# An attention stage with r in split products, k and v read out of PSUM, and two sums added by DMA

## The chip, the core and the metric

The kernel runs on one core of one Trainium2 chip. The metric is the device time of one execution in microseconds; lower is better. TensorE (PE) multiplies matrices into PSUM, VectorE (DVE) and ScalarE (ACT) work elementwise on SBUF and PSUM, GpSimd (POOL) and SyncE (SP) issue transfers. Each engine takes its own instructions strictly in the order in which they are written, and waits on semaphores.

## The reference, cut to what matters

```python
h = layernorm(x) * (1 + ca) + sa                  # x: 8 batches x 1024 tokens x 512 channels
xx = shifted by one token(h)
xk, xv, xr = (h * mix + xx * (1 - mix) for mix in (mix_k, mix_v, mix_r))
k, v, sr = xk @ Wk.T, xv @ Wv.T, sigmoid(xr @ Wr.T)
# per token, per channel, with w = -exp(time_decay), u = time_first, running maximum pp:
#   y  = (e1 * aa + e2 * v) / (e1 * bb + e2)      # e1 = exp(pp - q), e2 = exp(u + k - q)
#   aa, bb = e1' * aa + e2' * v, e1' * bb + e2'   # the states, the maximum taken along
x = x + ga * ((sr * y) @ Wo.T)
x = x + gb * ffn(layernorm(x) * (1 + cb) + sb)    # two matrices 512x4096 and 4096x512
```

ga, ca, sa and so on come from a small product of c with wmod. All data are F32.

## The kernel before, in words

`attention` handles the 16 steps of 512 tokens, two per batch (`h` = 0 and 1); `ffn` comes behind it and is not touched by the change. Channels lie on partitions, 4 tiles of 128; a step is done in two halves (`p` = 0 and 1, channel tiles 2p and 2p+1), counted on by `u`, two per step. All engines run the same loop over batches (`over_batches`), each with its own order of the calls, written out by hand; step s+1 is prepared, and step s-1 projected, while step s is computed.

**Preparing a step.** SP loads x into `xin` (`load_x`, L209). DVE takes statistics (`stats`, L669, `aggregate`), ACT normalises in place (`rstd_of`, `normalise`, L316; `neg_mean_rstd` on DVE between them), PE transposes into the PSUM tile `misc` (`transposes`, L505, two channel tiles at a time), ACT applies the modulation into `hT` (`modulate`, L328; it waits for DVE's `shift`, which sets the token in front). For m = k, v, r: ACT forms h * mix into `whole` (`mixprods`, L346), DVE adds the shifted part (`add_shifted`, L707). For k and v the sum is then split into a rounded part `mix_hi` (`mix_leading` on ACT, L356) and the rest `mix_lo` (`mix_rest` on DVE, L714).

**Projections.** `project` computes one half of k, v or r: 2 tiles x 4 contraction tiles. For m < SPLIT these are three products in F32R (hi x hi, hi x lo, lo x hi; L523 to L525), 24 matmuls of 512 columns; for r, 8 matmuls in plain F32 (L528), which the trace shows as 16 records. Each of k, v and r has one PSUM tile of two banks (`proj[m]`), so the next half's product waits until the last one is taken out.

**The recurrence.** ACT copies k and v out of PSUM (`evacuate_kv`, L366) and r through Relu and Exp (`evacuate_r`, L375, L377). DVE: `running_max` (two scans, L734, and a subtraction, L738), ACT: `state_weights` (L385 to L393) and `output_weight` (L402, L405), DVE: `denominator_states` (scans, L745), `weighted_values` (L751), `weighted_output` (L764), `denominator` (an addition, L768), `numerator_states` (scans, L757), `full_denominator` (L773, which waits for r's exponential), `numerator` (an addition, L779); ACT: `log_den` and `inverse` (L410, L415); DVE: `output` (L787) into `yT`.

**Output.** `out_project` (L546) multiplies `yT` of the step before by `wo_ga`, plain F32, in two halves of two token tiles, into `misc`, which it shares with the transposes. DVE adds the residual (`residual`, L802), SP stores (L223) and loads the next `xres` (L220). Once per batch DVE multiplies Wo by the gate (`gate_projection`, L794).

PE's order in a step is: two transposes of s+1, k of half 1, two transposes, v and r of half 1, half an output projection of s-1, k of half 0 of s+1, the other half, v and r of half 0. GpSimd issues nothing in this stage.

## Time and profile before

| | us |
|---|---|
| median of 3 runs | 1646.84 (1646.61 to 1646.99) |
| the profiled execution | 1645.78 |
| its span, first to last instruction | 1644.0 |
| busy in the span: PE, DVE, ACT, POOL | 1580.9, 1076.0, 917.8, 8.3 |
| transfers | 93.6 MB, all issued by SP; 16% of the DMA engines' time |

The span is cut by the profiler into 40 slices of 41 us. The attention stage fills the first 21 or so, the FFN the rest; in the first PE and DVE are both nearly full, in the second only PE. A matmul's record is longer than its distance to the next one, because matmuls overlap, so PE is read from start to start. The rows further down are read in the same way: a time in the trace's order gives an operation's true cost on its engine as the distance to the next start.

### The profile page before, as it was taken

Reading aid. Unit: us, or ns where it says so; the run is one execution under the profiler, and the core shown is the slowest. Engines: PE = TensorE matmul, PEld = TensorE weight load, DVE = VectorE, ACT = ScalarE, POOL = GpSimd, SP = SyncE. Lnnn points to the kernel's source line nnn. Section 1 sums busy time; section 2 is a strip of 40 time slices with the busy share of each in tenths; the row PEclk is TensorE's granted clock in tenths of the full one; section 3 lists DMA queues with packets and bytes.
Section 4 is the critical chain, followed back from the end, with each engine's and each line's share of the span. In section 5 each row is a group of like instructions: output and inputs, shape, how many; then the busy total and the mean of one; then the engine's idle time right before and its main releaser. Section 6 shows DMA issues by size and latency. Waiting matters only on the chain. (4 is left out here: it accounts for less than half of the span.)

```text
span 1644.0 us, 17248 instructions
## 1 busy us (share of the span) xinstructions
PE 1580.9 (96%) x6085; PEld 1113.7 (68%) x6085; DVE 1076.0 (65%) x1409; ACT 917.8 (56%) x1251; POOL 8.3 (1%) x14
## 2 busy tenths in 40 slices
PE   5989999999999999999999599999999999999997
PEld 3655666566665666565663488888888888888886
DVE  4899999999999999999894643232323332333336
ACT  4787887878878888888862562232323232222221
POOL 0000000000000000000000000000000000000000
PEclk9999999999999999999999799999999999999999
DMA  7001221112211122111311401010000000000212
GB/s 282 26 8 52 84 77 56 53 51 83 77 33 58 69 83 77 32 51 51 109 52 71 159 26 52 1 50 2 26 26 26 27 26 26 26 26 3 87 51 102
DMA packets 48277, 93.62 MB, mean 57 GB/s; under 512 B 3892, under 2 KB 3912, under 8 KB 48224
## 3 DMA queue, kind: packets, MB, share of 16 engines
q1 hardware_dynamic: 48224, 92.88, 16.3%
q8 instruction: 37, 0.61, 0.2%
q14 instruction: 16, 0.13, 0.0%
HBM read 71.87 MB, written 21.00 MB: 56 GB/s over the span
## 5 line engine op out<-in xcount | busy, mean ns | idle before, releaser
L1083 ACT ACTIVATE h_raw<-up 128x512 f32<-128x512 f32 x128 | 76.5, 597 | 470.0 <-PE up L1175 469.3
L1244 DVE TENSOR_TENSOR h_lo<-h_raw,h_hi 128x512 fp32r<-128x512 f32 x128 | 88.4, 692 | 242.3 <-ACT h_hi L1088 242.3
L528 PE MATMUL proj<-whole,wT 128*128 128x512 f32 x512 | 225.0, 593 | 2.0 <-DVE whole L707 2.0
L1254 DVE TENSOR_TENSOR y<-down,y 128x512 f32<-128x512 f32 x128 | 88.3, 691 | 211.7 <-PE down L1193 211.7
L546 PE MATMUL misc<-wo_ga,yT 128*128 128x512 f32 x512 | 225.1, 593 | 1.4 <-DVE wo_ga L794 1.4
L523 PE MATMUL proj<-mix_hi,wT_hi 128*128 128x512 f32 x512 | 215.5, 421 | 6.8 <-DVE mix_lo L714 6.8
L1173 PE MATMUL up<-xT_hi,w_hi 128*128 128x512 f32 x512 | 201.0, 393 | 5.1 <-issue 3.8
L524 PE MATMUL proj<-mix_lo,wT_hi 128*128 128x512 f32 x512 | 203.1, 397 | 0.0
L525 PE MATMUL proj<-mix_hi,wT_lo 128*128 128x512 f32 x512 | 203.1, 397 | 0.0
L1191 PE MATMUL down<-w_hi,h_hi 128*128 128x512 f32 x512 | 199.5, 390 | 0.9 <-ACT h_raw L1115 0.9
L1175 PE MATMUL up<-xT_hi,w_lo 128*128 128x512 f32 x512 | 200.1, 391 | 0.0
L1174 PE MATMUL up<-xT_lo,w_hi 128*128 128x512 f32 x512 | 199.9, 391 | 0.0
L1193 PE MATMUL down<-w_hi,h_lo 128*128 128x512 f32 x512 | 199.4, 389 | 0.0
L1192 PE MATMUL down<-w_lo,h_hi 128*128 128x512 f32 x512 | 199.4, 389 | 0.0
L546 PEld LDWEIGHTS misc<-wo_ga,yT 128*128 128x128 f32 x512 | 96.6, 190 | 119.0 <-issue 115.1
L528 PEld LDWEIGHTS proj<-whole,wT 128*128 128x128 f32 x512 | 97.2, 190 | 112.3 <-issue 107.0
L707 DVE SCALAR_TENSOR_TENSOR whole<-hT,one_less_mix,whole 128x512 f32<-128x512 f32 x192 | 134.9, 746 | 11.9 <-ACT whole L346 11.8
L346 ACT ACTIVATE whole<-hT,chan 128x512 f32<-128x512 f32 x192 | 123.9, 711 | 2.5 <-DVE mix_lo L714 2.5
L523 PEld LDWEIGHTS proj<-mix_hi,wT_hi 128*128 128x128 f32 x512 | 96.8, 189 | 39.9 <-DVE mix_lo L714 12.9
L1173 PEld LDWEIGHTS up<-xT_hi,w_hi 128*128 128x128 f32 x512 | 96.5, 189 | 27.3 <-issue 4.4
L524 PEld LDWEIGHTS proj<-mix_lo,wT_hi 128*128 128x128 f32 x512 | 96.9, 189 | 25.6 <-issue 4.8
L525 PEld LDWEIGHTS proj<-mix_hi,wT_lo 128*128 128x128 f32 x512 | 96.5, 189 | 23.5
(123 smaller groups left out, 2207.9 us busy)
## 6 DMA issues: line engine op xcount, KB each, us to landing
xin<-in_x SPq DMA_DIRECT2D x16, 1024.0 KB, 5.4
xres<-in_x SPq DMA_DIRECT2D x16, 1024.0 KB, 7.4
ffn_wraw<-in_w SPq DMA_DIRECT2D x16, 1024.0 KB, 5.4
out<-xres SPq DMA_DIRECT2D x15, 1024.0 KB, 4.7
x<-out SPq DMA_DIRECT2D x4, 1024.0 KB, 7.3
out<-y SPq DMA_DIRECT2D x16, 256.0 KB, 2.0
y<-out SPq DMA_DIRECT2D x3, 1024.0 KB, 12.0
whole<-in_wmod SPq DMA_DIRECT2D x1, 2048.0 KB, 14.5
```

The lines of the kernel that those rows point to most:

```text
L523: nc.tensor.matmul(proj[m][:, i], hi, mix_hi[:, m, c], start=(c == 0), stop=False)
L524: nc.tensor.matmul(proj[m][:, i], hi, mix_lo[:, m, c], start=False, stop=False)
L525: last = nc.tensor.matmul(proj[m][:, i], lo, mix_hi[:, m, c], start=False, stop=(c == CT - 1))
L528: last = nc.tensor.matmul(proj[m][:, i], per["wT"][:, m - SPLIT, c, d * P:(d + 1) * P], mix[m][:, c], start=(c == 0), stop=(c == CT - 1))
L546: last = nc.tensor.matmul(misc[:, t % 2], yT[:, h, c, t * P:(t + 1) * P], wo_ga[:, c], start=(c == 0), stop=(c == CT - 1))
L707: nc.vector.scalar_tensor_tensor(out=mix[m][:, c], in0=hT[:, c, 0:ST], scalar=per["one_less_mix"][:, m, c:c + 1], in1=mix[m][:, c], op0=AL ...
L1173: nc.tensor.matmul(up[:, f], hi, xT_hi[:, c, ts], start=(c == 0), stop=False)
L1174: nc.tensor.matmul(up[:, f], hi, xT_lo[:, c, ts], start=False, stop=False)
L1175: last = nc.tensor.matmul(up[:, f], lo, xT_hi[:, c, ts], start=False, stop=(c == CT - 1))
L1191: nc.tensor.matmul(down[:, t], hi, w2_hi[:, q, f], start=(f == 0), stop=False)
L1192: nc.tensor.matmul(down[:, t], hi, w2_lo[:, q, f], start=False, stop=False)
L1193: last = nc.tensor.matmul(down[:, t], lo, w2_hi[:, q, f], start=False, stop=(f == FT - 1))
```

## The change

r becomes the third split projection (`SPLIT = 3`): its sum gets `mix_hi` and `mix_lo` like k's and v's, and its weights a rounded part and a rest. `mix_lo` takes the place of `whole`, so that the three sums, their rests and the new r buffers fit. k and v are no longer copied out: the scans, the subtraction and the two products with v read `proj[0]` and `proj[1]`, and PE's next k waits for `kp_ready`, its next v for `n2_ready` and `e2v_ready`. The two additions of the recurrence (`denominator`, `numerator`) become transfers that GpSimd issues (`add_states`): 128 x 2 x 512 F32 from `state` added to `gw` and to `num`, which have two buffers. On PE both transposes and k of half 1 move ahead of r of half 0, behind v of half 0; the transposes of a step are done one step sooner. The orders on ACT and DVE change with it, and on DVE the gate product stands at the end of the even step. Where only buffer names or an index `q` change, lines are left out, as are the blank ones.

```diff
@@ -43,7 +43,7 @@
 ...
-SPLIT = 2
+SPLIT = 3
 ...
@@ -72,19 +72,18 @@
 ...
         mix_hi = sb("mix_hi", [P, SPLIT, CT, ST], F32R)
-        mix_lo = sb("mix_lo", [P, SPLIT, CT, ST], F32R)
-        whole = sb("whole", [P, 2, CT, ST])
-        mix = [whole[:, 0], whole[:, 1], whole[:, 1]]
+        whole_at = nc.sbuf_base
+        whole = sb("whole", [P, SPLIT, CT, ST])
+        mix_lo = nc.alloc_sbuf_tensor_at("mix_lo", [P, SPLIT, CT, ST], F32R, offset=whole_at)
+        mix = [whole[:, 0], whole[:, 1], whole[:, 2]]
 ...
-        k_bufs = sb("k_bufs", [P, 2, 2, ST])
-        kb, kp = k_bufs[:, 0], k_bufs[:, 1]
-        vb = sb("vb", [P, 2, 2, ST])
-        r_bufs = sb("r_bufs", [P, 2, 2, ST])
-        er = r_bufs[:, 0]
+        kp_er = sb("kp_er", [P, 2, 2, ST])
+        kp, er = kp_er[:, 0], kp_er[:, 1]
+        num = sb("num", [P, 2, 2, ST])
+        gw = sb("out_weight", [P, 2, 2, ST])
 ...
-        gw = sb("out_weight", [P, 2, ST])
 ...
@@ -291,6 +288,23 @@
 ...
                                pattern=[[-1, P]], channel_multiplier=1).then_inc(ident_ready, 1)
+            def add_states(u, p, q, old):
+                st = state[:, p]
+                if old:
+                    pool.wait_ge(den_added, u * 16)
+                pool.wait_ge(n2_ready, u + 1)
+                pool.wait_ge(den_state, u * 2 + 2)
+                pool.dma_start(gw[:, q], st[:, 2, :, 0:ST], accum_op=ALU.add).then_inc(den_added, 16)
+                if old:
+                    pool.wait_ge(num_added, u * 16)
+                pool.wait_ge(num_state, u * 2 + 2)
+                pool.dma_start(num[:, q], st[:, 1, :, 0:ST], accum_op=ALU.add).then_inc(num_added, 16)
+            for u in range(B * 4):
+                add_states(u, u % 2, u % 2, u > 0)
         @block.scalar
         def _(act):
 ...
@@ -331,40 +345,19 @@
 ...
-                if m == 0 and old:
 ...
+                if old:
 ...
+                    act.wait_ge(in_psum[m], s * 2)
 ...
-            def evacuate_kv(u, q, m, old):
 ...
-                nc.scalar.activation(kb if m == 0 else vb[:, q], proj[m][:], ACT.Copy
-                                     ).then_inc(k_ready if m == 0 else v_ready, 1)
 ...
@@ -392,27 +385,27 @@
 ...
-            def output_weight(u, p, old):
+            def output_weight(u, p, q, old):
                 if old:
 ...
-                    act.wait_ge(y_ready, u)
+                    act.wait_ge(y_ready, u - 1)
 ...
@@ -452,40 +444,30 @@
                     nb = b + h
                     behind = not (first and h == 0)
                     if ahead:
-                        modulate(s + 1, nb, range(0, 2), False)
+                        modulate(s + 1, nb, range(CT), False)
+                        mixprods(s + 1, 0, range(CT), True)
                     evacuate_r(u, behind)
                     if ahead:
-                        mixprods(s + 1, 0, range(0, 2), True)
-                    log_den(u)
-                    evacuate_kv(u + 1, 1, 0, True)
-                    if ahead:
-                        modulate(s + 1, nb, range(2, 4), False)
-                    inverse(u)
-                    if ahead:
-                        mixprods(s + 1, 0, range(2, 4), True)
+                        mix_leading(s + 1, 0)
+                    log_den(u, 0)
+                    inverse(u, 0)
                     state_weights(u + 1, 1)
-                    if ahead:
-                        mix_leading(s + 1, 0, True)
-                    evacuate_kv(u + 1, 1, 1, behind)
+                    output_weight(u + 1, 1, 1, behind)
                     if ahead:
                         mixprods(s + 1, 1, range(CT), True)
-                    output_weight(u + 1, 1, True)
-                    if ahead:
-                        mix_leading(s + 1, 1, True)
                     if not last:
                         rstd_of(s + 2)
+                        normalise(s + 2, h)
                     evacuate_r(u + 1, True)
                     if ahead:
-                        evacuate_kv(u + 2, 0, 0, True)
+                        mix_leading(s + 1, 1)
+                    log_den(u + 1, 1)
+                    inverse(u + 1, 1)
+                    if ahead:
                         mixprods(s + 1, 2, range(CT), True)
-                    log_den(u + 1)
-                    if not last:
-                        normalise(s + 2, h)
-                    inverse(u + 1)
-                    if ahead:
                         state_weights(u + 2, 0)
-                        evacuate_kv(u + 2, 0, 1, True)
-                        output_weight(u + 2, 0, True)
+                        mix_leading(s + 1, 2)
+                        output_weight(u + 2, 0, 0, True)
 ...
@@ -500,7 +482,7 @@
 ...
-                        pe.wait_ge(res_ready, s * 4 - 9 + c)
+                        pe.wait_ge(res_ready, s * 4 - 8)
 ...
@@ -514,7 +496,9 @@
 ...
-                        pe.wait_ge((k_ready, v_ready, r_taken)[m], u)
+                        pe.wait_ge((kp_ready, n2_ready, r_taken)[m], u)
+                        if m == MV:
+                            pe.wait_ge(e2v_ready, u)
 ...
@@ -603,12 +587,16 @@
 ...
-            pe.wait_ge(wt_lo_ready, 8)
+            pe.wait_ge(wt_lo_ready, 12)
             project(0, 0, 0, 0, range(0, 1), False)
 ...
-            pe.wait_ge(wt_even, 4)
-            pe.wait_ge(wt_odd, 4)
+            pe.wait_ge(wt_even, 2)
+            pe.wait_ge(wt_odd, 2)
+            pe.wait_ge(hT_ready, 4)
+            transposes(1, 1, range(0, 2), False)
+            project(0, 0, 1, 1, range(0, 1), True)
+            transposes(1, 1, range(2, 4), False)
             project(0, 0, 0, 0, range(2, 3), False)
 ...
@@ -616,19 +604,8 @@
 ...
-                    if ahead:
-                        if first:
-                            pe.wait_ge(hT_ready, s * 4 + 4)
-                        if first and h == 1:
-                            pe.wait_ge(gates_taken, 3)
-                        transposes(s + 1, 1 - h, range(0, 2), not first)
-                    project(s, h, 1, u + 1, range(0, 1), True)
-                    if ahead:
-                        transposes(s + 1, 1 - h, range(2, 4), not first)
+                    behind = not (first and h == 0)
                     project(s, h, 1, u + 1, range(1, 3), True)
-                    behind = not (first and h == 0)
                     if behind:
                         out_project(s - 1, b - 1 + h, 1 - h, range(0, 2), ahead)
                     else:
@@ -638,17 +615,28 @@
                     if behind:
                         out_project(s - 1, b - 1 + h, 1 - h, range(2, 4), ahead)
                     if ahead:
-                        project(s + 1, 1 - h, 0, u + 2, range(1, 3), True)
+                        project(s + 1, 1 - h, 0, u + 2, range(1, 2), True)
+                    if not last:
+                        if first and h == 0:
+                            pe.wait_ge(gates_taken, 3)
+                        transposes(s + 2, h, range(0, 2), behind)
+                    if ahead:
+                        project(s + 1, 1 - h, 1, u + 3, range(0, 1), True)
+                    if not last:
+                        transposes(s + 2, h, range(2, 4), True)
+                    if ahead:
+                        project(s + 1, 1 - h, 0, u + 2, range(2, 3), True)
 ...
@@ -726,16 +714,16 @@
 ...
-                dve.wait_ge(k_ready, u + 1)
+                dve.wait_ge(in_psum[0], u + 1)
 ...
                     nc.vector.tensor_tensor_scan(st[:, 0, i, 1:ST + 1], per["w"][:, c:c + 1].to_broadcast([P, ST]),
-                                                 kb[:, i], st[:, 0, i, 0:1], ALU.add, ALU.max
+                                                 proj[0][:, i], st[:, 0, i, 0:1], ALU.add, ALU.max
                                                  ).then_inc(max_ready, 1)
                 dve.wait_ge(max_ready, u * 2 + 2)
-                nc.vector.tensor_tensor(kp[:], kb[:], st[:, 0, :, 0:ST], ALU.subtract).then_inc(kp_ready, 1)
+                nc.vector.tensor_tensor(kp[:], proj[0][:], st[:, 0, :, 0:ST], ALU.subtract).then_inc(kp_ready, 1)
 ...
@@ -746,9 +734,11 @@
 ...
-                dve.wait_ge(v_ready, u + 1)
 ...
-                nc.vector.tensor_tensor(ha[:], ha[:], vb[:, q], ALU.mult).then_inc(e2v_ready, 1)
+                nc.vector.tensor_tensor(ha[:], ha[:], proj[1][:], ALU.mult).then_inc(e2v_ready, 1)
+                dve.wait_ge(gw_ready, u + 1)
+                nc.vector.tensor_tensor(num[:, q], gw[:, q], proj[1][:], ALU.mult).then_inc(n2_ready, 1)
 ...
@@ -757,34 +747,19 @@
 ...
-            def denominator(u, p):
-                dve.wait_ge(n2_ready, u + 1)
-                nc.vector.tensor_tensor(gw[:], gw[:], state[:, p, 2, :, 0:ST], ALU.add).then_inc(den_ready, 1)
 ...
-                dve.wait_ge(den_ready, u + 1)
-                nc.vector.scalar_tensor_tensor(out=gw[:], in0=er, scalar=1.0, in1=gw[:], op0=ALU.add,
+                dve.wait_ge(den_added, u * 16 + 16)
+                nc.vector.scalar_tensor_tensor(out=gw[:, q], in0=er, scalar=1.0, in1=gw[:, q], op0=ALU.add,
                                                op1=ALU.mult).then_inc(full_den_ready, 1)
-            def numerator(u, p, q):
-                dve.wait_ge(n2_ready, u + 1)
-                dve.wait_ge(num_state, u * 2 + 2)
-                nc.vector.tensor_tensor(vb[:, q], vb[:, q], state[:, p, 1, :, 0:ST], ALU.add).then_inc(num_ready, 1)
 ...
-                dve.wait_ge(num_ready, u + 1)
+                dve.wait_ge(num_added, u * 16 + 16)
                 dve.wait_ge(inv_ready, u + 1)
-                nc.vector.tensor_tensor(yT[:, h, 2 * p:2 * p + 2], vb[:, q], gw[:], ALU.mult).then_inc(y_ready, 1)
+                nc.vector.tensor_tensor(yT[:, h, 2 * p:2 * p + 2], num[:, q], gw[:, q], ALU.mult).then_inc(y_ready, 1)
 ...
@@ -860,6 +835,7 @@
 ...
             aggregate()
+            mix_rest(0, 2, (0, 2))
 ...
@@ -885,64 +861,51 @@
 ...
-                    if not last:
-                        stats(s + 2, h, b * 16 + 32, range(0, 3), True)
                     denominator_states(u, 0)
                     weighted_values(u, 0)
+                    numerator_states(u, 0)
+                    if ahead:
+                        add_shifted(s + 1, 0, range(CT))
                     if not last:
-                        stats(s + 2, h, b * 16 + 32, range(3, TT_), True)
-                    weighted_output(u, 0)
-                    denominator(u, 0)
-                    numerator_states(u, 0)
-                    full_denominator(u)
+                        stats(s + 2, h, b * 16 + 32, range(0, 2), True)
+                    full_denominator(u, 0)
                     state_start(u + 1, 1, h)
-                    numerator(u, 0, 0)
                     running_max(u + 1, 1)
-                    if h == 1:
+                    if ahead:
+                        mix_rest(s + 1, 0, (0, 2))
+                    output(u, 0, 0, h, s, not first)
+                    if first and h == 1:
                         gate_projection(b)
-                    if ahead:
-                        add_shifted(s + 1, 0, range(0, 2))
-                    output(u, 0, 0, h, s, not first)
-                    if ahead:
-                        add_shifted(s + 1, 0, range(2, 4))
                     if not last:
+                        stats(s + 2, h, b * 16 + 32, range(2, TT_), True)
                         dve.wait_ge(bn_ready, s * 4 + 12)
                     denominator_states(u + 1, 1)
                     if not last:
                         aggregate()
-                    if ahead:
-                        mix_rest(s + 1, 0, (0,))
                     weighted_values(u + 1, 1)
-                    if ahead:
-                        mix_rest(s + 1, 0, (2,))
+                    if not last:
+                        neg_mean_rstd(s + 2, True)
                     numerator_states(u + 1, 1)
-                    if ahead:
-                        add_shifted(s + 1, 1, range(CT))
                     if behind:
                         residual(s - 1, range(0, 2))
                     if ahead:
+                        add_shifted(s + 1, 1, range(CT))
+                    full_denominator(u + 1, 1)
+                    if ahead:
+                        state_start(u + 2, 0, 1 - h)
+                        running_max(u + 2, 0)
                         mix_rest(s + 1, 1, (0, 2))
-                    if not last:
-                        neg_mean_rstd(s + 2, True)
-                    weighted_output(u + 1, 1)
-                    if ahead:
-                        state_start(u + 2, 0, 1 - h)
-                        add_shifted(s + 1, 2, range(0, 1))
-                    denominator(u + 1, 1)
-                    if ahead:
-                        add_shifted(s + 1, 2, range(1, 2))
-                    full_denominator(u + 1)
-                    if ahead:
-                        add_shifted(s + 1, 2, range(2, 4))
-                    numerator(u + 1, 1, 1)
-                    if ahead:
-                        running_max(u + 2, 0)
-                    output(u + 1, 1, 1, h, s, not first)
                     if behind:
                         residual(s - 1, range(2, 4))
                     else:
                         gates()
+                    if ahead:
+                        add_shifted(s + 1, 2, range(CT))
+                    output(u + 1, 1, 1, h, s, not first)
+                    if ahead:
+                        mix_rest(s + 1, 2, (0, 2))
+                    if h == 0 and not first:
+                        gate_projection(b)
             over_batches(dve, batch)

```

## Rows read from the trace of the kernel before

**Rows 1.** The page: the span of the profiled execution.

```profile
span 1644.0 us, 17248 instructions
```

**Rows 2.** Windows by stage: columns in the first line; one batch of steps.

```profile
core 0: us, PE busy (x) PEld busy (x) DVE busy (x) ACT busy (x) POOL busy (x), PEclk, DMA share, GB/s
...
274.00:378.00 104.00, 103.30 (x352) 63.38 (x352) 99.40 (x126) 86.06 (x113) 0.00 (x0) 1.00 0.18 62
```

**Rows 3.** SyncE's queue in time: start us, length us, line, transfer.

```profile
324.16 0.40 SPq L223 DMA_DIRECT2D out<-xres  x1
...
387.46 0.37 SPq L209 DMA_DIRECT2D xin<-in_x  x1
...
428.32 0.40 SPq L223 DMA_DIRECT2D out<-xres  x1
```

**Rows 4.** TensorE in time: start us, us, line, tiles, count; steps at 400 and 452.

```profile
399.55 7.03 PE L546 MATMUL misc<-wo_ga,yT 128*128 128x512 f32 x16
...
412.01 7.03 PE L546 MATMUL misc<-wo_ga,yT 128*128 128x512 f32 x16
...
424.48 7.03 PE L528 MATMUL proj<-whole,wT 128*128 128x512 f32 x16
...
431.35 1.04 PE L505 MATMUL misc<-ident,xin 128*128 128x128 f32 x8
432.14 0.48 PE L523 MATMUL proj<-mix_hi,wT_hi 128*128 128x512 f32 x1
...
437.82 1.04 PE L505 MATMUL misc<-ident,xin 128*128 128x128 f32 x8
...
458.88 0.50 PE L523 MATMUL proj<-mix_hi,wT_hi 128*128 128x512 f32 x1 [0.68 <-DVE mix_lo L714]
```

**Rows 5.** VectorE in time, columns as before: consecutive operations of a step.

```profile
405.84 2.46 DVE L757 TENSOR_TENSOR_SCAN state<-state_bufs,state 128x512 f32<-128x512 f32 x2
408.21 2.72 DVE L707 SCALAR_TENSOR_TENSOR whole<-hT,one_less_mix,whole 128x512 f32<-128x512 f32 x4
410.84 1.29 DVE L802 TENSOR_TENSOR xres<-misc,xres 128x512 f32<-128x512 f32 x2
412.04 2.36 DVE L714 TENSOR_TENSOR mix_lo<-whole,mix_hi 128x1024 fp32r<-128x1024 f32 x2
414.31 0.16 DVE L682 SCALAR_TENSOR_TENSOR nmr<-mv,rstd 128x4 f32<-128x4 f32 x1
...
422.25 2.46 DVE L734 TENSOR_TENSOR_SCAN state<-w,state,k_bufs 128x512 f32<-128x512 f32 x2
...
425.88 1.22 DVE L787 TENSOR_TENSOR yT<-vb,out_weight 128x1024 f32<-128x1024 f32 x1
427.01 1.28 DVE L802 TENSOR_TENSOR xres<-misc,xres 128x512 f32<-128x512 f32 x2
```

**Rows 6.** Groups by line: busy us, mean ns of one; idle time before.

```profile
L768 DVE TENSOR_TENSOR out_weight<-out_weight,state 128x1024 f32<-128x1024 f32 x32 | 39.1, 1223 | 0.6
...
L707 DVE SCALAR_TENSOR_TENSOR whole<-hT,one_less_mix,whole 128x512 f32<-128x512 f32 x192 | 134.9, 746 | 11.9 <-ACT whole L346 11.8
...
L375 ACT ACTIVATE r_bufs<-proj,r_floor 128x1024 f32<-128x1024 f32 x32 | 35.3, 1103 | 0.0
...
L802 DVE TENSOR_TENSOR xres<-misc,xres 128x512 f32<-128x512 f32 x64 | 41.3, 685 | 11.8 <-PE misc L546 11.8
...
L794 DVE TENSOR_TENSOR wo_ga<-wT,gate 128x512 f32<-128x512 f32 x32 | 19.9, 685 | 0.0
```

**Rows 7.** DMA issues: transfer, count, KB each, median us from issue to landing.

```profile
xin<-in_x SPq DMA_DIRECT2D x16, 1024.0 KB, 5.4
xres<-in_x SPq DMA_DIRECT2D x16, 1024.0 KB, 7.4
...
out<-y SPq DMA_DIRECT2D x16, 256.0 KB, 2.0
...
y<-out SPq DMA_DIRECT2D x3, 1024.0 KB, 12.0
```

More of the change, by code:

```diff
@@ L94, in attention @@
         chan_rows = state_bufs[0:5 * CT, 0, 0, 0:P]
[L95 to L96 removed]
+        w_raw = [t[:].rearrange("p a b c -> p (a b) c") for t in (gw, num, kp_er)] + [wo_ga[:]]
+        wmod1 = whole[:, 0:2].rearrange("p m c t -> p (m c t)").rearrange("p (k n) -> p k n", k=CT)
         wmod_ga = yT[:, 1]
@@ L650, in _ @@
                 last.then_inc(mod2_rows_in_psum, 1)
-            pe.wait_ge(v_ready, STEPS * 2)
+            pe.wait_ge(n2_ready, STEPS * 2)
+            pe.wait_ge(e2v_ready, STEPS * 2)
             pe.wait_ge(mod2_rows_ready, 2)
```

56 lines of the change are left out of this document (18 added, 38 removed).

## The prediction

> **What bounds the kernel now.** I read the page's first lines for the span [rows 1], then the windows by stage. Between 170 and 794 us the attention stage repeats itself; one batch (two steps of 512 tokens) is one window of 104 us, and six such windows read alike [rows 2]: PE is busy 103.3 us, DVE 99.4, ACT 86.0. So PE and DVE are both nearly full, and a change that relieves only one of them wins little. The FFN, which follows, is not touched. The store of each even step leaves SP at 324.16, 428.32 and so on [rows 3], so a batch costs 104.2 us, and there are seven from the first step's output projection to that of the last step but one.
>
> PE's timeline in one step [rows 4] gives its pieces, from start to start. One r unit (8 plain F32 matmuls, shown as 16 records) is 6.87 us (424.48 to 431.35), four transposes with their switch 0.79 and k behind them 5.68. Half an output projection with a k unit behind it is 12.46 us, and the next such pair 12.47: the half is also 8 F32 matmuls, so 6.87, which leaves 5.60 for k (24 matmuls in three split products). The step adds up to 4 x 6.87 + 4 x 5.60 + 2 x 0.87 = 51.6 us, twice that 103.2: PE does nothing else, and the missing 1.0 us of the batch is where the gate product makes PE wait for mix_lo (0.68 us shown at 458.88) [rows 4].
>
> **The change, part by part.** Notation: step s has half 0 and half 1 (pairs of channel tiles), each with a k, a v and an r unit on PE; T is two transposes of a later step, O half an output projection.
>
> *PE.* r in three split products is the same instruction sequence as k: 5.60 in place of 6.87 [rows 4], 2 x 1.27 = 2.5 us less per step. The order becomes v1, r1, O, k0', O, v0', T, k1', T, r0' (a prime is the next step): the same switches, so PE needs 6 x 5.60 + 2 x 6.87 + 2 x 0.87 = 49.1 us per step.
>
> *DVE.* Per step it loses four 1024-element additions (L768, and L779 of the same shape), 1.14 each from start to start (425.88 to 427.01) [rows 5], mean 1.22 [rows 6], and gains one mix_rest for r, two subtractions, 2.27 (412.04 to 414.31) [rows 5]. That is -2.3 us per step, 94.8 of busy time per batch in place of 99.4: about 46.3 us for a step and 48.7 for the one that also holds the gate product (19.9 us over 8 batches [rows 6]).
>
> *ACT.* Four evacuations of k and v fall (1.0 each), two mix_hi of about the same length for r come in. ACT has 18 us per batch to spare [rows 2]; it counts only where DVE waits for it.
>
> *Operands in PSUM.* Per step DVE now reads PSUM in two k subtractions, four scans and four products with v. The page has a DVE addition out of PSUM (L802) and one out of SBUF of the same shape (L794): both 685 ns [rows 6]. A scan out of PSUM it does not have. I take 0 for all ten; the upper bound is the 0.06 us between L802 and the slowest other 512-element form (L707, 746 ns), 0.6 us a step or 7 us over the stage; below 0 there is nothing, since the scans' 1.23 us don't hang on where k lies. The Trainium skill, "VectorE: DVE Perf Modes", in the table of cycles beside its perf modes, gives PSUM to SBUF 120 cycles of fixed cost and SBUF to SBUF 58. By that (an estimate from its figures) ten reads would cost 0.65 us a step, the upper bound here; L802 against L794 does not bear it out.
>
> *The accumulating DMAs.* The trace has no transfer issued by POOL in this stage and none that adds, so their time L, from n2_ready (or num_state) to the semaphore, has to be bounded. Each moves 512 KB, and must read the target too, so 1 MB read. The lower end is 2.0 us, the 256 KB store; the upper 12.0, the 1 MB loads that queue behind others (y<-out). I take 5.4, the 1 MB load (xin) where the queues are empty, and 7.4, the 1 MB load that runs behind another (xres), where they are not [rows 7]. They are not empty in half 0: SP's load of xin waits for the transposes that now end a step, so it and xres are issued some 3 us into the next step (today 387.46, also in mid-step [rows 3]), just ahead of half 0's denominator sum at 5 us. Half 1's sum, at 26 us, has no large load beside it.
> Behind each sum DVE stands still in full_denominator with its whole queue. What is placed between n2 and full_denominator, in starts from [rows 5]: in half 0 numerator scans 2.37, add_shifted 2.63, two statistics 1.2 = 6.2 us; in half 1 the small op with a wait of 0.4 for rstd (ACT's own queue), 2.37, residual 1.20, 2.63 = 6.7 us. So 5.4 in half 1 is hidden, 7.4 in half 0 is 1.2 too long. The numerator sums have over 10 us until output() and cost nothing. On POOL nothing else waits.
>
> *What is late next.* I laid out one step with these durations. The tightest loop runs through three engines. DVE from half 0's full_denominator to the end of mix_rest of v: 1.14 + 0.1 + running max 3.63 + 2.27 + output 1.13 + 1.2 + scans 2.4 + 0.3 + two products 2.28 + 0.5 + 2.37 + 1.20 + 2.63 + 1.14 + 0.1 + 3.63 + 2.27 = 28.3 us [rows 5]. Then PE: v0', T, k1', T, r0' = 3 x 5.60 + 2 x 0.87, with the start and the drain 19.0 [rows 4]. Then ACT: the Relu out of PSUM 1.10 and an Exp of like length, with two semaphores 2.4 [rows 6], and DVE's next full_denominator. Sum 49.7 us, 0.6 over PE's own work: PE will wait before v0' for mix_lo. (The moved T waits for ACT's modulate, and that for DVE's shift at the head of the next step: 2 us ahead in my layout, just in time in the gate step.)
> The second loop is DVE alone: 46.3 + 0.4 = 46.7, in the gate step 49.1, plus what L exceeds its cover. With 7.4 in half 0 the gate step takes 49.1 + 1.2 = 50.3, the other (47.9) stays under 49.7. A batch: 49.7 + 50.3 = 100.0 in place of 104.2, -4.2, times seven -29 us.
>
> *Ends.* Before the first projection, r's weights need four subtractions more on DVE (0.6 to 0.7 each, as L802) and r's mix_rest (2.3) stands ahead of the first running max, while r0 no longer fills PE's time there. Some of it overlaps: +4 us, between 0 and 8.
>
> *Sum.* The profiled execution took 1645.78 us (span 1644.0 [rows 1]). 1645.8 - 29 + 4 = 1620.5. The median of the runs is 1.06 above the profiled one: **1622**. The unknowns of this case alone (ends 0 to 8, PSUM reads 0 to 7, half 0's L from 6 to 8) give 1614 to 1637.
>
> **The rivals.**
> A. *PE alone sets the pace*: the ACT link of the loop is shorter or the sums take under 6 us, and DVE keeps ahead. 2 x 49.1 = 98.2 per batch, -42 + 4: 1609, or 1605 if the ends cost nothing. For it: PE is at 99% today with a DVE just as full. Against: the loop of 49.7. Chance 0.17.
> B. *The sums become the bound (slower).* If an accumulating transfer takes 9 us in half 1 and 10 in half 0, full_denominator waits 2.3 and 3.8 us: DVE's own loop is 46.7 + 6.1 = 52.8, in the gate step 55.2, 108.0 a batch, +27 + 4: 1678. It decides from about 7.5 us in half 1 with 9.2 in half 0; at the far end, 12.0, it gives some 1750. For it: nothing in the trace bounds an adding DMA, and the loads already show 7.4 and 12.0 for 1 MB [rows 7]. Against: that those had other large transfers in front. The Trainium skill, "DMA: Bandwidth & Descriptors", section "Anatomy of one DMA", fits 2.0 us + bytes / 436 GB/s to a POOL transfer, so 3.2 us here (an estimate); by it both sums would be hidden and A or the forecast would hold. No run here shows it. Chance 0.15, and 0.02 for other losses of like size.
> C. *Half way*: 7.4 in half 1 and 9 in half 0. Then 49.7 + 0.7 and 49.1 + 2.8 + 0.7, 103.0 a batch, -8 + 4: 1643. Chance 0.16, of which 0.06 within 0.2%.
> D. *The split r is not shorter*: a unit would stay at 6.87 and PE's step at 51.6, time about as before. k's own rows speak plainly against it; it is within the 0.02 above.
>
> **How the numbers follow.** Forecast 0.50, A 0.17, C 0.16, B and like losses 0.17. A measurement of this kernel can tell about 0.2% (3.3 us) from no change. Faster: 0.50 + 0.17 + 0.10 = 0.77; same 0.06; slower 0.17. The range for 8 in 10 goes from A without cost at the ends, 1605, past C to the first part of B, 1655.
>
> **What would show it.** A batch by SP's stores: 100 us (A 98.2, B over 104). r units on PE at 5.60, and no 16-record F32 group but O. DVE's idle time ahead of full_denominator: under 0.5 us in half 1 and 1 to 2 in half 0 where the sums are as I take them, 2 to 4 in both under B, and then released by the DMA; PE waiting for mix_lo ahead of v0', about 0.6 us a step. The k scans and v products out of PSUM at 1.23 and 1.22 us, as before. Half 0's denominator sum landing later than half 1's would show the loads in its way. I am wrong if the sums take over 7.5 us in half 1, or if the first step costs much over 8 us.

## The result and the profile after

| kernel | median, us | profiled execution, us (span) | ratio to before, 95% interval |
|---|---|---|---|
| before | 1646.89 (1644.26 to 1647.23, 6 runs) | 1645.78 (1644.0) | |
| changed | 1655.72 (1653.54 to 1661.30, 6 runs) | 1654.68 (1652.9) | 1.0061 [1.0042, 1.008] |

The forecast was 1622, between 1605 and 1655, faster with 0.77. The changed kernel is slower by 0.6% and lies just outside the range.

I follow the path of the prediction. First the windows: one step each, from the start of an output projection to the next; columns as in [rows 2].

```profile
403.30:453.10 49.80, 49.30 (x193) 34.65 (x192) 45.11 (x60) 38.43 (x50) 4.86 (x4) 1.00 0.43 105
453.10:508.30 55.20, 51.15 (x193) 35.71 (x192) 50.26 (x63) 45.18 (x60) 4.83 (x4) 0.97 0.42 100
508.30:558.10 49.80, 49.31 (x193) 34.64 (x192) 45.40 (x60) 38.40 (x50) 4.87 (x4) 1.00 0.43 105
558.10:614.20 56.10, 52.35 (x194) 36.69 (x193) 49.96 (x63) 45.21 (x60) 4.86 (x4) 0.94 0.41 98
```

Every second step takes 49.8 us, what the forecast's loop gave (49.7). The step between them takes 53.6 in the first full batch and 55.2 to 56.1 in the next four; in the sixth, where no load stands beside the sum, it takes 49.85. O0 to O15 are the first halves of the output projections, counted from the first. From O1 to O13 (six batches) a batch is 104.1 us on average, before 104.2:

```profile
194.94 7.03 PE L530 MATMUL misc<-wo_ga,yT 128*128 128x512 f32 x16
819.74 7.03 PE L530 MATMUL misc<-wo_ga,yT 128*128 128x512 f32 x16
```

So within the repeating stage the change won nothing, where 100.0 was forecast. The granted clock is under 1.00 in the last four of the long steps; before it was 1.00 in this stage [rows 2].

Why the long step is long is in three queues. SP's and POOL's transfers in time (start, length of the issue), an odd and an even step; under them the issue-to-landing time of the two denominator sums (L298) at 438.45 and 489.58:

```profile
436.71 0.37 SPq L206 DMA_DIRECT2D xin<-in_x  x1
437.35 0.37 SPq L217 DMA_DIRECT2D xres<-in_x  x1
491.90 0.37 SPq L206 DMA_DIRECT2D xin<-in_x  x1
492.55 1.09 SPq L217 DMA_DIRECT2D xres<-in_x  x1
438.45 1.21 POOL L298 DMA_DIRECT2D out_weight<-state  x1 [21.89 <-DVE num L741]
448.57 1.22 POOL L303 DMA_DIRECT2D num<-state  x1 [8.91 <-issue]
489.58 1.21 POOL L298 DMA_DIRECT2D out_weight<-state  x1 [19.29 <-DVE num L741]
out_weight<-state POOLq DMA_DIRECT2D x1, 512.0 KB, 9.8
out_weight<-state POOLq DMA_DIRECT2D x1, 512.0 KB, 5.6
```

In the odd step both 1 MB loads of SP stand 1 to 2 us ahead of half 0's sum, and it lands after 9.8 us; in the even step the sum is 2.3 us ahead of them and lands after 5.6. (Odd is `h` = 1, the step behind the gate product: there DVE comes to the sum later against PE, whose transposes release SP's loads.) Over the stage (170 to 820 us) the medians are, for comparison with [rows 7], sums 5.1 and 5.0, and xres 10.1 in place of 7.4:

```profile
xres<-in_x SPq DMA_DIRECT2D x13, 1024.0 KB, 10.1
out_weight<-state POOLq DMA_DIRECT2D x25, 512.0 KB, 5.1
num<-state POOLq DMA_DIRECT2D x25, 512.0 KB, 5.0
```

What the late sum does in the odd step, on ACT (r's exponential, L370; the second row is the even step's), DVE (full_denominator, L753) and PE (v0', L507 to L509):

```profile
443.29 1.15 ACT L370 ACTIVATE kp_er<-kp_er,r_floor 128x1024 f32<-128x1024 f32 x1
498.47 1.15 ACT L370 ACTIVATE kp_er<-kp_er,r_floor 128x1024 f32<-128x1024 f32 x1
448.26 1.22 DVE L753 SCALAR_TENSOR_TENSOR out_weight<-kp_er,out_weight 128x1024 f32<-128x1024 f32 x1 [4.21 <-DMA out_weight<-state]
466.51 7.13 PE L530 MATMUL misc<-wo_ga,yT 128*128 128x512 f32 x16 [0.74 <-DVE xres L777]
476.95 0.51 PE L507 MATMUL proj<-mix_hi,wT_hi 128*128 128x512 f32 x1 [3.31 <-DVE mix_lo L702]
477.52 0.39 PE L509 MATMUL proj<-mix_hi,wT_lo 128*128 128x512 f32 x1
478.94 0.63 PE L508 MATMUL proj<-mix_lo,wT_hi 128*128 128x512 f32 x1
```

full_denominator needs r's exponential (443.29 + 1.15 = 444.4) and the sum (438.45 + 9.8 = 448.25). It starts 3.8 us behind the exponential, and PE stands 3.31 + 0.74 us in that step: 49.8 + 3.8 = 53.6, the shortest of the long steps. In the even step the exponential ends at 499.6, 10.0 behind the sum's issue, and the sum's 5.6 are hidden. In the longer ones of the odd steps the matmuls behind the wait have records of 0.63 us in place of 0.39 for a while: the lower of the two clock levels (1.2 against 2.4 GHz), after PE had stood still. (In the first long step, with the same 3.31 us of standing still at 268.52, the clock stayed at 1.00.) PE's busy time rises from 49.3 to 51.2 and 52.4. Over the wait that makes the steps another 1.6 to 2.5 us longer (55.2 and 56.1 against 53.6).

What went as forecast, in the groups by line (busy us, mean ns):

```profile
L722 DVE TENSOR_TENSOR_SCAN state<-w,state,proj 128x512 f32<-128x512 f32 x64 | 78.4, 1268 | 2.6 <-PE proj L509 0.7
L741 DVE TENSOR_TENSOR num<-out_weight,proj 128x1024 f32<-128x1024 f32 x32 | 38.9, 1215 | 0.0
```

The scans out of PSUM take 1268 ns (before, out of SBUF, 1272), the products with v 1215; the additions of [rows 6] took 1223, so the operands in PSUM cost nothing.

The ends: the first output projection starts at 144.27 us (before 136.52), +7.8; from O13 to O15 78.4 us (before 72.2), +6.2. With -4.3 from O0 to O13 and -0.8 behind O15 that is the +8.9 of the spans; of the -4.3, 4.1 lie between O0 and O1, ahead of the six batches. The late sum is in the ends too: the sum issued at 123.18 takes 9.8 us, and the one at 802.57, with 2 MB of weights and xres 0.6 and 1.0 us behind it, 11.5, and DVE waits for it:

```profile
814.21 1.23 DVE L753 SCALAR_TENSOR_TENSOR out_weight<-kp_er,out_weight 128x1024 f32<-128x1024 f32 x1 [6.60 <-DMA out_weight<-state]
```

### The profile page after: what moved, and what is told of

Same layout as the page of the kernel before. It is cut to its first block and busy times, and to the rows that moved or that the text cites. A ratio compares the mean times of both kernels' runs of the same rounds, so it can differ in the third digit from the quotient of the medians.

```text
span 1652.9 us, 17687 instructions
## 1 busy us (share of the span) xinstructions
PE 1556.5 (94%) x6341; PEld 1169.0 (71%) x6341; DVE 1041.4 (63%) x1379; ACT 897.5 (54%) x1221; POOL 85.9 (5%) x78
## 5 line engine op out<-in xcount | busy, mean ns | idle before, releaser
L507 PE MATMUL proj<-mix_hi,wT_hi 128*128 128x512 f32 x768 | 320.1, 417 | 29.4 <-DVE mix_lo L702 29.4
L509 PE MATMUL proj<-mix_hi,wT_lo 128*128 128x512 f32 x768 | 308.6, 402 | 0.0
L508 PE MATMUL proj<-mix_lo,wT_hi 128*128 128x512 f32 x768 | 308.3, 401 | 0.0
L530 PE MATMUL misc<-wo_ga,yT 128*128 128x512 f32 x512 | 228.7, 600 | 11.1 <-DVE wo_ga L769 6.1
L507 PEld LDWEIGHTS proj<-mix_hi,wT_hi 128*128 128x128 f32 x768 | 147.8, 192 | 78.3 <-DVE mix_lo L702 40.9
L508 PEld LDWEIGHTS proj<-mix_lo,wT_hi 128*128 128x128 f32 x768 | 148.0, 193 | 37.2 <-issue 3.6
L509 PEld LDWEIGHTS proj<-mix_hi,wT_lo 128*128 128x128 f32 x768 | 147.3, 192 | 36.6
L695 DVE SCALAR_TENSOR_TENSOR whole<-hT,one_less_mix,whole 128x512 f32<-128x512 f32 x192 | 131.0, 744 | 16.1 <-ACT whole L354 16.0
L702 DVE TENSOR_TENSOR mix_lo<-whole,mix_hi 128x1024 fp32r<-128x1024 f32 x96 | 112.9, 1217 | 1.8 <-ACT mix_hi L360 1.8
L1154 PEld LDWEIGHTS down<-w_hi,h_hi 128*128 128x128 f32 x512 | 96.1, 188 | 21.2 <-issue 1.3
## 6 DMA issues: line engine op xcount, KB each, us to landing
xres<-in_x SPq DMA_DIRECT2D x16, 1024.0 KB, 10.1
```

What stands on the lines that cost most here:

```text
L507: nc.tensor.matmul(proj[m][:, i], hi, mix_hi[:, m, c], start=(c == 0), stop=False)
L508: nc.tensor.matmul(proj[m][:, i], hi, mix_lo[:, m, c], start=False, stop=False)
L509: last = nc.tensor.matmul(proj[m][:, i], lo, mix_hi[:, m, c], start=False, stop=(c == CT - 1))
L530: last = nc.tensor.matmul(misc[:, t % 2], yT[:, h, c, t * P:(t + 1) * P], wo_ga[:, c], start=(c == 0), stop=(c == CT - 1))
L695: nc.vector.scalar_tensor_tensor(out=mix[m][:, c], in0=hT[:, c, 0:ST], scalar=per["one_less_mix"][:, m, c:c + 1], in1=mix[m][:, c], op0=AL ...
L1154: nc.tensor.matmul(down[:, t], hi, w2_hi[:, q, f], start=(f == 0), stop=False)
```

## The experiments

Theory: SP's loads, ahead of half 0's sum in the odd steps, stretch it past r's exponential; the lower clock is added to that, and nothing else in the repeating stage is lost. Rivals: an adding transfer is slow of itself; the new order is slow; the wait would only move. Each kernel is the changed one with the edit shown. Times are medians; "a batch" is the mean of six, O1 to O13, in the profiled execution.

| | edit | us | ratio to before | a batch |
|---|---|---|---|---|
| | changed kernel | 1655.7 | 1.006 [1.004, 1.008] | 104.1 |
| 1 | SP's loads behind half 0's numerator sum | 1622.5 | 0.986 [0.984, 0.987] | 99.7 |
| 2 | SP's loads behind half 0's denominator sum | 1649.8 | 1.002 [1.000, 1.003] | 102.1 |
| 3 | sums on DVE | 1674.4 | 1.018 [1.016, 1.019] | 107.3 |
| 4 | filler ahead of v0' | 1655.1 | 1.006 [1.004, 1.008] | 103.7 |
| 5 | as 1, xin not delayed | 1624.1 | 0.987 [0.985, 0.989] | 99.9 |
| 6 | 1 + mix_rest ahead of running max | 1614.4 | 0.980 [0.979, 0.982] | 98.4 |
| 7 | 1 + another order at the start | 1621.3 | 0.985 [0.983, 0.986] | 99.7 |
| 8 | 1 + another order at the end | 1621.5 | 0.985 [0.983, 0.986] | 99.7 |
| 9 | mix_rest ahead of running max alone | 1651.3 | 1.003 [1.002, 1.004] | 103.1 |
| 10 | 4, not in the first batch | 1650.5 | 1.003 [1.002, 1.004] | 103.9 |

**1. Loads behind the numerator sum.**

```diff
                     if left > h:
                         sp.wait_ge(xnT_in_psum, s * 4 + 8)
+                        sp.wait_ge(num_added, u * 16 + 16)
                         load_x(b + 1 + h, 1 - h)
...
             def residual(step, wait_stored, u=None):
+                if u is not None:
+                    sp.wait_ge(num_added, u * 16 + 16)
                 sp.dma_start(xres[:], ...
```

> SP issues its 1 MB loads (xin, xres, and the last batch's weights) only when half 0's numerator sum of that step has landed; nothing else differs from the changed kernel. Theory (the loads in front stretch half 0's denominator sum from 5 to 10 us): that sum lands 5.0 to 5.3 us after its issue in every step, DVE's 3.9 to 4.2 us ahead of full_denominator fall to under 0.5, PE's 3.3 us ahead of v0' to under 1, the granted clock of a batch goes back to 0.99 to 1.00, a batch takes 98.5 to 100 in place of 103.4 to 106, and the time is 1622 to 1632. Rival 1 (an adding transfer in half 0 takes 10 us by itself, or from what DVE, ACT or the number queue do): no change, 1655. Rival 2 (the loads only moved the wait: xres or xin comes too late for its own reader): the 4 us turn up ahead of the residual or the statistics, 1650 to 1660.

Measured: 1622.5. Two windows, and the median of the denominator sums (170 to 820 us):

```profile
442.50:492.40 49.90, 49.42 (x194) 34.71 (x193) 46.47 (x59) 41.85 (x56) 4.83 (x4) 1.00 0.49 131
492.40:542.10 49.70, 49.21 (x193) 34.61 (x192) 48.69 (x64) 41.58 (x54) 4.87 (x4) 1.00 0.36 85
out_weight<-state POOLq DMA_DIRECT2D x26, 512.0 KB, 5.0
```

Odd and even steps are both 49.8, the clock is 1.00, the sum lands in 5.0 us, DVE has no wait for a sum left between O1 and O13, PE 0.5 us a step for mix_lo. The theory's numbers hold, but for one: ahead of full_denominator DVE still stands 0.5 to 0.6 us in odd and 2.4 in even steps, now for r's exponential. Both rivals fall. The 33 us came from the place of SP's loads alone; in the profiled executions 26.6 of 31.6 lie between O0 and O13, 1.8 ahead of them and 3.9 between O13 and O15.

**2. Loads behind the denominator sum only,** in the same places.

```diff
                         sp.wait_ge(xnT_in_psum, s * 4 + 8)
-                        sp.wait_ge(num_added, u * 16 + 16)
+                        sp.wait_ge(den_added, u * 16 + 16)
```

> As the first, but SP's loads wait only for half 0's denominator sum, so they run beside the numerator sum. Theory: the denominator sum lands in 5.0 to 5.3, but now the numerator sum takes about 10 us and lands some 15.5 us after the denominator's issue, where output() wants it after about 13: DVE waits 1 to 3 us there, a batch takes 101 to 103, the time is 1634 to 1645, between the changed kernel and the first. Rival 1: no change, 1655. If the numerator sum is not stretched by loads that start after it was queued: as the first, 1622 to 1632.

Measured: 1649.8; the profiled execution took 1641.2. The stretch moved to the numerator sum, as expected: it is issued beside the loads and lands after 10.6 to 11.2 us. The load and the sum at 388.5:

```profile
xin<-in_x SPq DMA_DIRECT2D x1, 1024.0 KB, 6.2
num<-state POOLq DMA_DIRECT2D x1, 512.0 KB, 10.6
```

DVE waits up to 3.1 us at output, 15.8 us in 11 places, and a batch takes 102.1. The profiled execution lies in the expected range, the median 5 us above it; why its runs spread from 1641 to 1653 is open.

**3. Sums on DVE.**

```diff
-                dve.wait_ge(den_added, u * 16 + 16)
+                nc.vector.tensor_tensor(gw[:, q], gw[:, q], state[:, q, 2, :, 0:ST], ALU.add).then_inc(den_added, 1)
...
-                dve.wait_ge(num_added, u * 16 + 16)
+                nc.vector.tensor_tensor(num[:, q], num[:, q], state[:, p, 1, :, 0:ST], ALU.add).then_inc(num_added, 1)
```

> The changed kernel with the four sums of a step as additions on DVE (1.14 us each from start to start) in place of the accumulating DMAs; split r, PSUM operands and order stay. Theory: the sums as DMAs are the one loss of the repeating stage, and they cost 4.5 us a batch against 9.1 of DVE work saved; with the sums on DVE its loop is 46.7 + 4.6 = 51.3 and 53.7 with the gate product, so a batch of 104 to 106, 1653 to 1668. Rival 1 (a POOL-issued transfer also slows DVE's own instructions or ACT's): DVE's instructions get shorter by over 2% and the batch comes under 102, under 1640. Rival 3 (the new order, not the sums, costs the time): the batch stays 104 with PE still waiting 3 us at the same place for something other than DVE.

Measured: 1674.4, above the range. A batch is 107.3, not 104 to 106; an odd and an even step:

```profile
360.70:413.20 52.50, 49.35 (x194) 34.64 (x193) 51.44 (x64) 42.28 (x56) 0.00 (x0) 1.00 0.19 65
413.20:466.70 53.50, 50.82 (x193) 35.77 (x192) 52.96 (x67) 41.12 (x54) 0.00 (x0) 0.97 0.16 59
```

DVE is busy 51.4 and 53.0 us of the step, and PE waits for mix_lo in every step (38.1 us in 12 waits, 4.6 at most), with the clock down in nine of the twelve. The expectation had counted DVE's additions, but not the start, which is 3.3 us later still (O0 at 147.61), nor some 2 us a batch in which DVE waits for ACT. Whether the lower clock makes those waits was not separated. DVE's own instructions did not get shorter (products with v 1215 ns in both), so POOL's transfers don't slow them. Set beside experiment 1, the sums as DMAs are worth 52 us of this kernel once nothing stands in their way.

**4 and 10. A filler for the clock.** 12 matmuls of 512 columns ahead of v0' in odd steps; the diff is that of 10, which leaves out the first batch (in 4, `behind` stands in place of `not first`).

```diff
+                    if ahead and not first and h == 1:
+                        pe.wait_ge(n2_ready, u + 2)
+                        pe.wait_ge(e2v_ready, u + 2)
+                        for j in range(12):
+                            nc.tensor.matmul(proj[1][:, 0], per["wT_hi"][:, 0, j % CT, 0:P], mix_hi[:, 0, j % CT],
+                                             start=(j == 0), stop=(j == 11))
                     if ahead:
                         project(s + 1, 1 - h, 0, u + 2, range(1, 2), True)
```

> The changed kernel with 12 extra matmuls (2.8 us at full clock, into the PSUM tile that v0' then starts anew) where PE waits for mix_lo ahead of v0' in every odd step; DVE's wait is untouched. Theory (about 2 us of the later batches are PE at the lower clock level after its 3.3 us of standing still): the clock of those windows goes back to 0.99 to 1.00, a batch from 105 to 106 to 103.4, the time 1643 to 1649. Rival (the wait for mix_lo alone sets the batch, and the clock fall lies in time that PE has to spare): no change, 1653 to 1657.

> The fourth experiment again, but with no filler in the first batch, where PE had no wait to fill and it cost about 3 us. Theory (1.6 to 2.5 us of each later batch are PE at its lower clock level after standing still): 6 batches with at most 3.8 us of wait each and a clock of 1.00, 103.4 a batch, the time 1645 to 1652 against 1655.7 of the changed kernel. Rival (the clock fall costs nothing): 1654 to 1658.

Measured: 1655.1 and 1650.5. Experiment 4 missed its number and has the rival's; in the first batch PE has no wait to fill and loses 2.8 us (O0 to O1 53.5 in place of 50.7). The odd steps of 10, with a step in which it went wrong:

```profile
454.00:507.60 53.60, 52.39 (x205) 36.84 (x205) 50.20 (x63) 45.16 (x60) 4.83 (x4) 1.00 0.41 103
557.50:611.40 53.90, 52.39 (x205) 36.84 (x204) 50.46 (x63) 45.17 (x60) 4.86 (x4) 1.00 0.42 103
715.10:768.20 53.10, 50.89 (x193) 35.83 (x192) 50.49 (x66) 43.40 (x57) 4.86 (x4) 0.97 0.35 79
```

The clock of the odd steps is 1.00 and they take 53.6 to 53.9 in place of 55.2 to 56.1; over five of them 7.3 us less than in the changed kernel. The rest of the time is the wait, which the filler leaves. Most of the 7.3 is given back: in the last row, an even step, PE is early enough that SP's loads come 0.6 and 1.0 us behind the sum, which takes 10.4 us there (5.2 in the changed kernel), and the steps from O11 to O13 are 5.3 us longer. So a batch is 103.9, not the 103.4 expected, and that the time of 10 lies in its range is partly luck: 3.9 of its 4.1 us in the profiled executions are won between O13 and O15, where 10 has no filler and the sum at 800.90 took 5.5 us in place of 11.5. What the odd steps show is that the lower clock is a cost of its own, 1.6 to 2.2 us in each step that has it, and the smaller part.

**5. xin ahead, xres behind.** Against 1:

```diff
                         sp.wait_ge(xnT_in_psum, s * 4 + 8)
-                        sp.wait_ge(num_added, u * 16 + 16)
                         load_x(b + 1 + h, 1 - h)
```

> As the first experiment, but only xres (and the last batch's weights) wait for half 0's numerator sum; xin is issued as in the changed kernel, in odd steps 1.7 us ahead of the denominator sum. So one 1 MB load stands in the sum's way, not two. Theory (the sum shares the DMA engines with what was queued before it, so its time grows with the bytes ahead): it lands 6.5 to 8.5 us after its issue in odd steps, DVE waits 1 to 2.7 us there, a batch takes 100.5 to 102.3, the time is 1630 to 1642. Rival (any load ahead makes the sum wait to the same point): 10 us, 1650 to 1655. Rival (xres, 0.6 us later, is what does it): 5 to 5.5 us, 1622 to 1626.

Measured: 1624.1; a batch 99.9, like 1. The two denominator sums of a batch, with xin 0.8 us behind the one and 1.7 us ahead of the other:

```profile
374.09 1.21 POOL L302 DMA_DIRECT2D out_weight<-state  x1 [19.28 <-DVE num L745]
374.90 0.37 SPq L206 DMA_DIRECT2D xin<-in_x  x1
424.74 0.37 SPq L206 DMA_DIRECT2D xin<-in_x  x1
426.43 1.21 POOL L302 DMA_DIRECT2D out_weight<-state  x1 [21.89 <-DVE num L745]
out_weight<-state POOLq DMA_DIRECT2D x1, 512.0 KB, 8.6
out_weight<-state POOLq DMA_DIRECT2D x1, 512.0 KB, 5.7
```

The time is that of the last expectation, but not its mechanism. One load stretches the sum too: to 5.7 to 6.2 us where it is 1.7 us ahead, and to 8.5 or more (once 9.8) where it is issued 0.6 to 0.8 us behind it. So in the odd steps xin alone adds about 1 us to the sum's 5.0, and the rest of the 9.5 to 9.8 comes only with xres beside it. Little time is lost, because of what the sum has to meet: here the end of r's exponential comes 6.0 us after the sum's issue in odd steps and 8.5 in even ones. The sums land with it, at most 0.2 us behind it; only the one of 9.8, in an even step, is 1.3 us late, and that step takes 51.0.

**6. mix_rest ahead of running max, with 1.**

```diff
                     if ahead:
+                        mix_rest(s + 1, 1, (0, 2))
                         state_start(u + 2, 0, 1 - h)
                         running_max(u + 2, 0)
-                        mix_rest(s + 1, 1, (0, 2))
```

> The first experiment with one more edit: in half 1 DVE does mix_rest of the next step's v ahead of state_start and running_max of its half 0, not behind them. That takes 3.7 us out of the loop DVE, PE, ACT, DVE of the prediction. Theory (that loop of 49.7 us, not PE alone, sets the step): PE no longer waits for mix_lo ahead of v0', a step takes 49.1 to 49.3 in place of 49.8, the time is 1612 to 1617. Rival (the later kp, by 2.3 us, holds up ACT's state weights or k1' and gives it back, or the 0.5 us wait was covered by something else): a step of 49.7 to 50.5, 1621 to 1630.

Measured: 1614.4, as expected. Two steps:

```profile
389.40:438.80 49.40, 49.39 (x194) 34.65 (x194) 48.40 (x63) 41.41 (x55) 4.86 (x4) 1.00 0.39 94
438.80:487.90 49.10, 49.10 (x194) 34.77 (x193) 46.86 (x60) 42.27 (x56) 4.83 (x4) 1.00 0.49 127
```

PE has no wait for mix_lo left and is busy for all of the step. The loop of 49.7 us was real, and PE's own 49.1 comes next. This version beats the kernel before by 2.0%.

**9. The same edit alone.**

> The changed kernel with only the edit of the sixth experiment: in half 1 DVE does mix_rest of the next step's v ahead of running_max of its half 0; SP's loads stay in front of half 0's denominator sum. Theory (the late sum costs PE time only because DVE's running max stands between it and v0', and DVE's own list comes next): the sum still lands 9.5 to 10 us after its issue in odd steps and DVE still waits 3 to 4.2 us, but PE no longer stands still ahead of v0' for over 1 us and the clock stays at 0.99 to 1.00; odd steps go by DVE's list, 46.7 + 4.2 = 50.9, even ones by PE, 49.2; a batch of 99.5 to 101, 1622 to 1634. Rival (the late sum costs its 4 us wherever mix_rest stands): a batch of 103 to 104, 1645 to 1655.

Measured: 1651.3; the rival held, and my expectation fell. PE no longer waits for mix_lo, but 15.8 us in 8 places ahead of the transposes, for ACT's modulate, which waits for DVE's shift at the head of a step. And since PE comes sooner, SP's loads now stand ahead of the sum in even steps as well. Two steps running:

```profile
485.86 0.37 SPq L206 DMA_DIRECT2D xin<-in_x  x1
486.51 0.37 SPq L217 DMA_DIRECT2D xres<-in_x  x1
539.53 0.37 SPq L206 DMA_DIRECT2D xin<-in_x  x1
540.16 0.37 SPq L217 DMA_DIRECT2D xres<-in_x  x1
497.42 1.23 DVE L753 SCALAR_TENSOR_TENSOR out_weight<-kp_er,out_weight 128x1024 f32<-128x1024 f32 x1 [3.75 <-DMA out_weight<-state]
550.95 1.23 DVE L753 SCALAR_TENSOR_TENSOR out_weight<-kp_er,out_weight 128x1024 f32<-128x1024 f32 x1 [3.67 <-DMA out_weight<-state]
```

The sums take 8.1 to 9.3 us in ten steps running, and DVE waits 2.5 to 3.8 us for each, which it can't make up. So the edit of 6 is worth 8 us (1 against 6) where the sums land in time, and 4 where they don't.

**7 and 8. The ends, with 1.** 7: DVE's first running max and ACT's first state weights ahead of r's mix_rest and of the second normalise, PE's first r ahead of the transposes and k1. 8: the last modulation's 16 matmuls between the halves of the last but one output projection. The core of both, 7 first:

```diff
+            state_start(0, 0, 0)
             add_shifted(0, 2, range(CT))
+            running_max(0, 0)
             aggregate()
             mix_rest(0, 2, (0, 2))
             neg_mean_rstd(1, True)
-            state_start(0, 0, 0)
-            running_max(0, 0)
...
+                    if not ahead:
+                        mod2_rows_matmuls()
                     if behind:
                         out_project(s - 1, b - 1 + h, 1 - h, range(2, 4), ahead)
```

> The first experiment with the start of the stage reordered: DVE's first running max ahead of r's mix_rest, ACT's first state weights ahead of normalise of step 1, PE's r0 ahead of the transposes of step 1 and k1. Theory (the head's extra 6 to 8 us are r's preparation put ahead of the first running max, 5 us, and ACT's normalise ahead of the state weights): the first output projection starts at 136.5 to 139.5 in place of 142.5, the time is 1616 to 1620. Rival (the head is bound by DVE's list of work up to there, whatever its order): 141 to 144, 1621 to 1625.

> The first experiment with the last modulation's 16 matmuls moved on PE from behind the last but one output projection to between its halves, where PE waits 2.9 us for the residual. Theory (at the end PE has no next step to fill its waits, and these matmuls stand in front of the last output projection): from the last but one to the last output projection 21 to 23 us in place of 27.0, the time is 1616 to 1619. Rival (the last output projection waits for y, not for PE): 26 to 27, 1621 to 1624.

Measured: 1621.3 and 1621.5, no different from experiment 1 beyond the noise; in both cases the rival's time, in 8 not by the rival's reason. In 7 the running max starts at 53.69 us in place of 60.33, but DVE then waits 4.92 us for ACT's `mixprods`, which stands behind normalise, transposes and modulate, and O0 starts at 142.58 (142.46 in 1). In 8 the last output projection starts at 862.06, sooner by 3.8 us, and DVE then stands before the residual:

```profile
870.29 1.31 DVE L786 TENSOR_TENSOR xres<-misc,xres 128x512 f32<-128x512 f32 x2 [8.10 <-DMA xres<-in_x]
860.86 0.38 SPq L222 DMA_DIRECT2D out<-xres  x1
865.20 0.37 SPq L278 DMA_DIRECT2D xres<-in_x  x1
```

In 8 the end is bound by the one xres buffer: the store of the last but one step, then the load for the last. What the +7.8 at the start consists of is not settled: it is not the first running max alone.

## Why the prediction was wrong

*PE.* Right. r takes 5.60 in place of 6.87, the sequence of a step 49.1; experiment 6 shows it as the bound when all else is out of the way.

*DVE, ACT, operands in PSUM.* Right. DVE is busy 45 to 50 us a step; PSUM costs nothing. The rule cited there from the Trainium skill ("VectorE: DVE Perf Modes"), with its 120 against 58 cycles, is not borne out by these reads.

*What is late next.* Right: the loop of 49.7, met as 49.8 in every step that no sum disturbs, and undone by experiment 6.

*The accumulating DMAs.* Here it failed, for half 0. 5.4 for half 1 was right (5.0 to 5.1, hidden), and that SP's loads would come just ahead of half 0's sum was said. Three things in that step were wrong:
- *The size of L.* I took 7.4, a load behind one other [rows 7]; two loads stood ahead, and it was 9.5 to 9.8 in the odd steps (5.1 to 8.5 in the even ones). 10 us stood in rival B, as a price of the sum and not of its neighbours.
- *What it is set against.* I held L against DVE's list: cover 6.2, and two kinds of step with slack to 49.7. But full_denominator is a link of the loop itself. What counts is when r's exponential ends: 6.0 us after the sum's issue in odd steps, 8.5 to 11.2 in even ones. The 3.8 us over it went straight into the step.
- *Which step.* I put the excess into the step with the gate product; it falls on the one behind it, where the gate product has put the sum, but not the loads, later.

*The clock.* Missed: I counted PE's waits at their length. After 3.3 us of standing still PE ran at the lower level for a while, which cost 1.6 to 2.5 us in four of the five odd steps from O2 to O11.

*Ends.* Forecast +4 (0 to 8), measured +7.8 at the start and +6.2 at the end, together outside its bounds. The end was not in the sum at all; the start lies at the edge of its range. Some 5.7 of these 14 us are the late sum again, and experiment 1 takes them back.

In sum: repeating stage -4 in place of -29, ends +14 in place of +4; 34 us, of which experiment 1 gives back 33 by moving SP's loads. That its 1622 is the forecast's number is partly chance: its batches are the forecast's (99.7 against 100.0), and its larger ends (O0 +5.9, O13 to O15 +2.4) meet a stage that won 31.

*The rivals.* B named the mechanism (the sum's landing ahead of full_denominator) with the sums themselves as its cause, and asked for 7.5 us in half 1 too; half 1 was undisturbed. C, half way, was nearest in time, for the same wrong reason. The sentence under "What would show it", that half 0's sum landing later than half 1's would show the loads in its way, was the right test.

## What to carry to other kernels

The time of a small transfer that something waits for can hang on what other queues have in flight at its issue (here 5.0 us alone, 9.8 behind two loads). So before work is moved to a DMA, look at when the large loads are released, and delay those that have slack: here a wait ahead of SP's loads was worth 33 us. Hold a new latency against the latest other input of the instruction that waits for it, not against the free time of its engine. And an engine made faster moves the loads that it releases (experiments 9 and 10): the collision can come back in another step.

## What the runs showed of the hardware

- A 512 KB transfer that adds to its target in SBUF, issued by POOL, takes 5.0 to 5.1 us from issue to landing with nothing beside it, about as long as a plain 1 MB load (xin, 5.1 to 5.5 in experiment 1), and 8.1 to 11.5 where two large loads are issued 1 to 3 us before it or up to 1.5 us behind it. The forecast named the Trainium skill's fit ("DMA: Bandwidth & Descriptors", "Anatomy of one DMA"), 3.2 us by an estimate from it; the runs show 5.0. The same page, "Queues, rings and completion order", says that a DMA engine takes turns between the queues that have work for it. This agrees with experiment 5 where the load is issued just behind the sum (8.6 us): between 378.5 and 381.5 us, with both running, the two queues send nearly the same number of packets (first two rows: the sum's queue, SP's queue). It does not explain the odd step of the changed kernel. There SP's loads send 804 packets between the sum's issue and 443.7, 5.3 us later, and the sum none (last row), where a sum alone begins after 1.7 us; why it stands still is open.

```profile
q0 software_dynamic: 190, 0.38, 67.6%
q1 hardware_dynamic: 204, 0.42, 41.2%
q1 hardware_dynamic: 804, 1.61, 95.8%
```

- The issue of the second sum never begins before the first has landed: 0.3 us behind its landing in every step (448.57 against 448.25), though its data are ready 8 us before in the odd steps (scans at 437.77 of 2.45 us) and the program has no such wait. Its cause is open.
